# Expert tiles five to a step in four steps, and the output gates spread over three steps with six buffers

## The chip, the cores and the metric

The kernel runs on one core of one Trainium2 chip. The metric is the device time of one execution in microseconds (us). The core has five engines with a queue each: TensorE (PE, matrix multiplications; its weight loads are listed as PEld), VectorE (DVE), ScalarE (ACT), GpSimd (POOL) and SyncE (SP, which here only issues DMA transfers). They wait for each other by semaphores, and each works through its queue in the order of the program.

## The reference

The input is x, 16 sequences of 256 tokens with 128 features, all in float32. First each token is normalised over its features, xn = layernorm(x). Then two branches start from xn:

- Attention with 16 heads of 8 features: q, k and v come from dense weights plus a low-rank correction, s = q k^T / sqrt(8) + slope_h (i - j), causal mask, softmax, times v, and an output projection.
- A mixture of 8 experts: token by token the expert with the largest routing logit is chosen. The reference runs every expert over the tokens with the others' tokens set to zero, `h = relu(xi @ W1[i] + b1[i]); out += h @ W2[i] + b2[i]`, so that a token gets its own expert's output and a constant row from each of the others.

The result is x + attention(xn) * silu(experts(xn)).

## The kernel before, in words

There are 16 steps, i = 0 to 15, one to a sequence, and 6 turns to a step, g = 0 to 5. The attention's scores are cut into 11 units (pairs of heads by blocks of 64 rows); a turn has two units, the last turn one. Each engine's program is one loop over (i, g) with tables of places, such as `TILES_AT[i, g]`, that say what else is issued in a turn. The order within an engine is thus written out by hand; between engines only semaphores act.

In a turn TensorE multiplies the score units of sequence i and, up to step 13, the same units of sequence i + 2 for their row maxima. In turns 0, 2 and 4 it multiplies probabilities by values (`values`), in turn 1 it projects q and k of sequence i + 4 (`project`, up to step 11), in turn 2 it transposes the maxima of sequence i + 1 (`turn_max`), in turn 4 it projects the attention's output (`out_project`). ScalarE takes the exponentials; VectorE reduces the maxima (L819) and turns, divides and turns back the values of the sequence before (L1027 to L1045, "head turn" below); GpSimd splits the maxima into parts (`max_parts`, L579 to L587) and fills the values. SP copies the bf16 parts of q and k into the stacks that the scores read (`store_both`, `store_q`, `store_k`) and the maximum rows (`load_max_rows`); scores of turn 0 wait for those stacks (`stack_ready`, L1246).

The experts' part: tokens are sorted by expert into 39 tiles of 128 rows. GpSimd gathers a tile's rows with an indirect DMA (`fetch_rows`, L538); TensorE transposes four tiles at once (a quad, `turn_rows`, L1358), ScalarE copies them out and copies each tile's expert weights into one of three slots (L745). At place t of the list `TURNS` TensorE runs the hidden layer of tile t (`hidden`, L1366) and the output of tile t - 1 (`output`, L1374), VectorE takes the maximum with the bias (L1052) and adds the constant row (L1058), and one place later GpSimd scatters the rows back to DRAM (`scatter_y`, L560).

When all scatters have landed, SP loads the expert rows back in 8 chunks of 256 KB (`load_y`, L459). Per chunk ScalarE takes a tanh (L733), VectorE forms the gate (`gate_product`, L1064), multiplies by the attention's output and adds x (L1070, L1076), and SP stores it. `GATE_AT`, `PRODUCT_AT` and `GATED_AT` place these. The tanh goes into one of two buffers that lie in weight slots.

Before, tiles stand in turns 3, 4 and 5 of step 3 and then four to a step in turns 0, 2, 3 and 5; the last output is in turn (13,0), loads start in (13,2), the tanhs in (14,0).

Of the kernel before, what the change touches and what calls it, by code (L numbers as in the profile page):

```python
# [28 lines left out]
ALU = mybir.AluOpType  # L29
ACT = mybir.ActivationFunctionType  # L30
# [3 lines left out]
NB, T, D = 16, 256, 128  # L34
# [12 lines left out]
SLOT_TILES = (NB * T + E * (P - 1)) // P  # L47
# [34 lines left out]
NG = len(GROUPS)  # L82
# [9 lines left out]


ROWS_TURN = 3 * NG + 2
TILE_OFFSETS = (1, 2, 4, 5)
TURNS = [ROWS_TURN + 1 + t if t < 4 else ROWS_TURN - 1 + t // 4 * NG + TILE_OFFSETS[t % 4] for t in range(SLOT_TILES + 1)]
PLACES = [divmod(g, NG) for g in TURNS]
TILES_AT = {place: (t,) for t, place in enumerate(PLACES)}
SCATTER_TURNS = [n for n in range(ROWS_TURN + 3, TURNS[-1] + 1) if n % NG in (0, 2, 3, 5)] + [TURNS[-1]]
QUADS = (SLOT_TILES + 3) // 4  # L100
ROWS_PLACE = divmod(ROWS_TURN, NG)
TURN_AT = {PLACES[4 * q - 2]: q for q in range(2, QUADS)} | {ROWS_PLACE: 0, divmod(TURNS[4] - 1, NG): 1}
FETCH_AT = {divmod(ROWS_TURN - 4 + t, NG): (t,) for t in range(12)}
FETCH_AT |= {divmod(TURNS[4 * (t // 4) - 2] - (7, 6, 4, 3)[t % 4], NG): (t,) for t in range(12, SLOT_TILES)}
SECOND_LAYER_AT = {(0, 1): 0, (0, 3): 1, (0, 5): 2, (1, 0): 3, (1, 1): 4, (1, 2): 5, (1, 3): 6, (1, 4): 7}
FIRST_LAYER_AT = {(1, 5): (0,), (2, 0): (1, 2), (2, 1): (3,), (2, 2): (4,), (2, 3): (5,), (2, 4): (6, 7)}
KEEP_ROWS_AT = {(0, 2): 0, (0, 4): 1, (1, 0): 2, (1, 2): 3}
# [31 lines left out]

CHUNK = 4  # L140
CHUNKS = NT // CHUNK
FIRST_LOAD = TURNS[-1] + 2
LOAD_AT = {divmod(FIRST_LOAD + c, NG): c for c in range(CHUNKS)}
GATE_AT = {divmod(FIRST_LOAD + n, NG): c for c, n in enumerate((4, 5, 6, 8, 9, 10, 11, 12))}
PRODUCT_AT = {divmod(i * NG + g + 1, NG): c for (i, g), c in GATE_AT.items()}
GATED_AT = {divmod(FIRST_LOAD + n, NG): c for c, n in enumerate((6, 7, 8, 10, 12, 13, 14))}
STORE_AT = {divmod(i * NG + g + 1, NG): c for (i, g), c in GATED_AT.items()}


# [61 lines left out]
def program(nc, x, w_dense, lora, br, b1, w_experts, const_f32, const_bf16, const_rows, zero_rows, out):  # L211
# [14 lines left out]
    with ctx:  # L226
# [94 lines left out]
        w_slot = [w_slots[:, r] for r in range(3)]  # L321
# [8 lines left out]
        rt = xs_slot[:, :, :, :].rearrange("p r j d -> p (r j d)")[:, 0:3 * NT * E].rearrange("p (c n) -> p c n", c=3)  # L330
        y_slot = sb("y_slot", [P, 3, D])
        y_tok = xn_all
        gate_e = [w_slot[r][:, 0:CHUNK * D].rearrange("p (j d) -> p j d", d=D) for r in range(2)]


        names = """x_in0 x_in1 x_in2 x_in3 x_in4 dense_in ident_in constants_in masks_in later_in br_in b1_in b1_pad b1_spread nmax_r2 zero_src lora_ps w_eff_done first_layers_in second_layers_in
# [8 lines left out]
        S = {n: sem(n) for n in names}  # L345
# [3 lines left out]
        def wait(eng, name, value):  # L349

            if value > 0:
                eng.wait_ge(S[name], value)
# [44 lines left out]
        def _(sp):  # L397
# [110 lines left out]
            sp.dma_start(out_tiles[:, NT - 2:NT, :], y_tok[:, NT - 2:NT, :]).then_inc(S["stored"], 16)  # L508
            sp.wait_ge(S["stored"], (CHUNKS + 1) * 16)


        @block.gpsimd
        def _(pool):
# [97 lines left out]
            for i in range(NB):  # L611
                for g, units in enumerate(GROUPS):
# [5 lines left out]
                    for t in range(SLOT_TILES):  # L618
                        if SCATTER_TURNS[t] == i * NG + g:
                            if g in (0, 3):  # L620
# [13 lines left out]
        def _(act):  # L634
# [93 lines left out]
            def gate_tanh(c):  # L728

                tiles = slice(CHUNK * c, CHUNK * (c + 1))  # L730
                act.wait_ge(S[f"gathered{c}"], 16)
                wait(act, "gate_done", c - 1)
                act.activation(gate_e[c % 2], y_tok[:, tiles, :], ACT.Tanh, scale=0.5).then_inc(S["tanh_done"], 1)  # L733

            def turn_rows(q):
                bank, emptied = wait_act_full(act, "rows", q)
# [18 lines left out]
            for i in range(NB):  # L755
                for g, units in enumerate(GROUPS):
                    for u in units:
                        n, pairs, ln_u = lens(u)
# [40 lines left out]
        def _(dve):  # L799
# [260 lines left out]
            def gate_product(c):  # L1060

                tiles = slice(CHUNK * c, CHUNK * (c + 1))
                dve.wait_ge(S["tanh_done"], c + 1)
                dve.scalar_tensor_tensor(y_tok[:, tiles, :], gate_e[c % 2], 1.0, y_tok[:, tiles, :], ALU.add, ALU.mult).then_inc(S["gate_done"], 1)  # L1064

            def gated(c, tiles):

# [10 lines left out]
            for i in range(NB):  # L1078
                for g, units in enumerate(GROUPS):
# [44 lines left out]
                    if (i, g) in GATED_AT:  # L1124
                        c = GATED_AT[i, g]
# [10 lines left out]
            tiles = slice(NT - 2, NT)  # L1136
# [424 lines left out]
```

## Time and profile before

| | |
|---|---|
| median of 3 runs | 289.98 us (289.52 to 290.69) |
| profiled execution | 291.05 us |
| its span | 289.2 us |
| mean granted TensorE clock | 0.984 |
| PE busy | 269.1 us (93%) |
| DVE busy | 228.2 us (79%) |
| ACT busy | 185.8 us (64%) |
| POOL busy | 153.2 us (53%) |

The span runs from the first to the last instruction; the execution's own time includes what lies around it. Matmuls are pipelined, so a busy TensorE is not one at its peak. A step is found in TensorE's timeline by its first score units (64x256 multiplications on L1280); steps 5 to 11 begin 16.6 us apart, and step 12 begins at 237.17.

### The profile page before, as it was taken

Reading aid. Unit: us, or ns where it says so; the run is one execution under the profiler, and the core shown is the slowest. Engines: PE = TensorE matmul, PEld = TensorE weight load, DVE = VectorE, ACT = ScalarE, POOL = GpSimd, SP = SyncE. Lnnn points to the kernel's source line nnn. Section 1 sums busy time; section 2 is a strip of 40 time slices with the busy share of each in tenths; the row PEclk is TensorE's granted clock in tenths of the full one; section 3 lists DMA queues with packets and bytes.
Section 4 is the critical chain, followed back from the end, with each engine's and each line's share of the span. In section 5 each row is a group of like instructions: output and inputs, shape, how many; then the busy total and the mean of one; then the engine's idle time right before and its main releaser. Section 6 shows DMA issues by size and latency. Waiting matters only on the chain.

```text
span 289.2 us, 12795 instructions
## 1 busy us (share of the span) xinstructions
PE 269.1 (93%) x5196; PEld 204.1 (71%) x5196; DVE 228.2 (79%) x483; ACT 185.8 (64%) x331; POOL 153.2 (53%) x226
## 2 busy tenths in 40 slices
PE   8999999877998999999999999999999999979882
PEld 3546565545775788888788888888888888856551
DVE  3788999899988468686876859687785968677996
ACT  2345355555458668777777877777787776558960
POOL 3173384115447566867776676767667544463000
PEclk9999999999999799999999999999999999999978
DMA  4799664396644533231523633242424613118643
GB/s 133 200 242 211 141 173 133 93 282 191 193 145 115 134 101 86 72 102 52 136 58 104 149 88 86 59 120 62 117 70 99 147 51 89 38 45 239 167 142 110
DMA packets 52122, 35.98 MB, mean 124 GB/s; under 512 B 5240, under 2 KB 48504, under 8 KB 51936
## 3 DMA queue, kind: packets, MB, share of 16 engines
q1 hardware_dynamic: 47832, 28.90, 37.2%
q0 software_dynamic: 2496, 5.12, 7.0%
q10 hardware_dynamic: 1736, 1.15, 1.6%
q8 instruction: 42, 0.69, 1.0%
q14 instruction: 16, 0.13, 0.2%
HBM read 15.28 MB, written 6.75 MB: 76 GB/s over the span
## 4 chain that ended last, share of the span: by engine, by line
PE 72%; DVE 16%; issue 5%; POOL 2%; DMA 2%; SPq 1%; ACT 1%; POOLq 0%; DVEq 0%; ACTq 0%
PE bank L1366 14%; PE bank L1374 12%; PE bank L1280 12%; PE bank L1331 11%; DVE row_max L819 4%; PE bank L1190 4%; PE bank L1288 4%; PE bank L1164 3%; PE bank L1350 3%; PE bank L1260 2%; PE bank L1358 2%; DVE w_slots L984 1%; PE bank L1183 1%; DMA xs_slot<-normalised_rows,from_row 1%; DVE xn_all L1064 1%
## 5 line engine op out<-in xcount | busy, mean ns | idle before, releaser
L819 DVE TENSOR_REDUCE row_max<-bank 128x2 f32<-128x512 f32 (+3 forms) x176 | 105.4, 626 | 18.8 <-PE bank L1268 16.2
L763 ACT ACTIVATE probs<-bank 128x512 f32<-128x512 f32 (+1 forms) x176 | 89.5, 558 | 45.0 <-PE bank L1288 43.9
L1280 PE MATMUL bank<-qk_stack 64*64 64x64 bf16 (+3 forms) x1024 | 61.6, 238 | 5.3 <-ACT probs L763 2.4
L1260 PE MATMUL bank<-qk_stack 64*64 64x64 bf16 (+3 forms) x1024 | 61.6, 237 | 1.0 <-DMA qk_stack<-parts 0.7
L560 POOL DMA_INDIRECT expert_rows<-y_slot,token_of x39 | 38.7, 991 | 35.8 <-PE bank L1366 21.4
L538 POOL DMA_INDIRECT xs_slot<-normalised_rows,from_row x39 | 39.7, 1019 | 22.7 <-PE bank L1288 15.3
L1280 PEld LDWEIGHTS bank<-qk_stack 64*64 64x64 bf16 x1024 | 34.8, 109 | 22.6 <-issue 10.6
L1331 PE MATMUL bank<-probs,v_diag 128*32 128x64 f32 (+3 forms) x1024 | 46.0, 309 | 1.1 <-issue 0.9
L745 ACT ACTIVATE w_slots<-w_all 128x1156 f32 x39 | 45.5, 1167 | 2.3 <-issue 1.5
L1366 PE MATMUL bank<-xsT_slot,w_slots 128*128 128x128 f32 x312 | 44.5, 286 | 0.2 <-issue 0.2
L1288 PE MATMUL bank<-cb 64*64 64x128 bf16 (+2 forms) x352 | 44.0, 245 | 0.0
L1268 PE MATMUL bank<-cb 64*64 64x128 bf16 (+2 forms) x352 | 43.2, 242 | 0.0
L1052 DVE TENSOR_TENSOR hT<-bank,w_slots 128x512 f32<-128x512 f32 x39 | 27.0, 691 | 19.6 <-PE bank L1366 19.5
L1374 PE MATMUL bank<-w_slots,hT 128*128 128x128 f32 x312 | 41.3, 275 | 0.0
L1366 PEld LDWEIGHTS bank<-xsT_slot,w_slots 128*128 128x128 f32 x312 | 38.0, 192 | 3.1 <-issue 0.8
L1374 PEld LDWEIGHTS bank<-w_slots,hT 128*128 128x128 f32 x312 | 38.0, 192 | 0.1
L1260 PEld LDWEIGHTS bank<-qk_stack 64*64 64x64 bf16 x1024 | 33.6, 107 | 5.6 <-issue 4.2
L1331 PEld LDWEIGHTS bank<-probs,v_diag 128*32 128x32 f32 x1024 | 24.8, 110 | 12.3 <-issue 1.9
L525 POOL TENSOR_TENSOR parts<-rem,parts 128x512 bf16<-128x512 f32 x15 | 17.5, 1165 | 17.2 <-ACT parts L664 16.9
L1288 PEld LDWEIGHTS bank<-cb 64*64 64x64 bf16 x352 | 20.2, 109 | 0.0
L1164 PE MATMUL bank<-zeros 128*128 128x512 bf16 x54 | 17.3, 438 | 2.5 <-DVE xs_slot L963 1.5
L1268 PEld LDWEIGHTS bank<-cb 64*64 64x64 bf16 x352 | 19.6, 108 | 0.0
(132 smaller groups left out, 346.6 us busy)
## 6 DMA issues: line engine op xcount, KB each, us to landing
qk_stack<-parts SPq DMA_DIRECT2D x120, 64.0 KB, 2.1
qk_stack<-parts SPq DMA_DIRECT2D x32, 128.0 KB
w_all<-w_experts SPq DMA_DIRECT2D x16, 256.0 KB, 3.5
x_all<-x SPq DMA_DIRECT2D x7, 512.0 KB, 5.7
normalised_rows<-xn_all SPq DMA_DIRECT2D x4, 512.0 KB, 4.2
xn_all<-expert_rows SPq DMA_DIRECT2D x8, 256.0 KB, 4.7
out<-xn_all SPq DMA_DIRECT2D x7, 256.0 KB, 2.8
xs_slot<-normalised_rows,from_row POOLq DMA_INDIRECT x39, 3.6
```

Of the source, the lines that this page charges most:

```text
L538: pool.indirect_dma_start(xs_slot[:, q % 2, t % 4, :], None, xn_dram[:, :], bass.IndirectOffsetOnAxis(from_row[:, t:t + 1], axis=0)).then_ ...
L560: pool.indirect_dma_start(y_dram[:, :], bass.IndirectOffsetOnAxis(token_of[:, t:t + 1], axis=0), y_slot[:, t % 3, :], None).then_inc(S[f"y ...
L745: act.activation(w_slot[t % 3], w_all[:, bass.ds(e, 1), :].rearrange("p o f -> p (o f)"), ACT.Copy).then_inc(S["w_done"], 1)
L763: act.activation(probs[:, m % PROBS, 0:w], bank[:, 0:w], ACT.Exp).then_inc(emptied, 1)
L819: dve.tensor_reduce(row_max[b % 2][:, n, pairs[0]:pairs[-1] + 1], bank[:, 0:ln_u * len(pairs)].rearrange("p (c k) -> p c k", k=ln_u), AX.X ...
L1260: pe.matmul(bank[to, c * ln_u:(c + 1) * ln_u], q[rows, p, n * BLK:(n + 1) * BLK], k[rows, p, 0:(n + 1) * BLK], start=(c == 0), stop=False, ...
L1268: last = pe.matmul(bank[to, 0:ln_u * len(pairs)].rearrange("p (c k) -> p c k", k=ln_u)[:, :, n * BLK:], ident_b[rows, rows], mask_qk[rows] ...
L1280: pe.matmul(bank[rows, c * ln_u:(c + 1) * ln_u], k[rows, p, kb * BLK:(kb + 1) * BLK], q[rows, p, kb * BLK:], start=(c == 0), stop=False, s ...
L1288: last = pe.matmul(bank[rows, 0:ln_u * len(pairs)].rearrange("p (c k) -> p c k", k=ln_u)[:, :, 0:BLK], ident_b[rows, rows], mask_kq[rows]. ...
L1331: last = pe.matmul(pv_bank[32 * j:32 * j + 32, half * T + kb * BLK:(half + 1) * T], v_diag[b % 2][:, kb, p, :], probs[:, (b * NU + w) % PR ...
L1366: last = pe.matmul(bank[:, c * P:(c + 1) * P], w_slot[t % 3][:, c * P:(c + 1) * P], xsT_slot[:, t // 4 % 2, t % 4, :], start=(c == 0), sto ...
L1374: last = pe.matmul(bank[:, 0:D], hT[:, t % 2, c, :], w_slot[t % 3][:, W2 + c * D:W2 + (c + 1) * D], start=(c == 0), stop=(c == NC_H - 1))
```

## The change

Tiles stand in turns 1, 2, 4 and 5 of steps 4, 9, 10 and 11, and in turns 1 to 5 of steps 5 to 8. The last place is (11,5). A quad is transposed two places ahead of its first tile, by `TURN_AT`, which takes its places from `TURNS`: quad 1 moves from (4,1) to (4,0), quad 2 from (4,5) to (4,4), quad 3 from (5,5) to (5,3), quad 9 from (11,5) to (10,4). The gathers of tiles 0 to 11 keep their places; those from 12 on stand at most one to a turn, and four to seven turns before their quad's transposition, where that leaves room. A scatter stands one turn after its output. The loads start in (12,1), the tanhs stand in (12,4) to (14,4), the gated products in (14,2) to (15,4), and six buffers for the tanh lie in the three weight slots.

```diff
-TILE_OFFSETS = (1, 2, 4, 5)
-TURNS = [ROWS_TURN + 1 + t if t < 4 else ROWS_TURN - 1 + t // 4 * NG + TILE_OFFSETS[t % 4] for t in range(SLOT_TILES + 1)]
+FOUR_TILES, FIVE_TILES, FIVE_STEPS = (1, 2, 4, 5), (1, 2, 3, 4, 5), (5, 6, 7, 8)
+TURNS = [ROWS_TURN + 1 + t for t in range(4)] + [i * NG + g for i in range(4, 12) for g in (FIVE_TILES if i in FIVE_STEPS else FOUR_TILES)]
+assert len(TURNS) == SLOT_TILES + 1
...
-SCATTER_TURNS = [n for n in range(ROWS_TURN + 3, TURNS[-1] + 1) if n % NG in (0, 2, 3, 5)] + [TURNS[-1]]
+SCATTER_TURNS = [n + 1 for n in TURNS[1:-1]] + [TURNS[-1]]
...
-FETCH_AT |= {divmod(TURNS[4 * (t // 4) - 2] - (7, 6, 4, 3)[t % 4], NG): (t,) for t in range(12, SLOT_TILES)}
+LAST_FETCH = ROWS_TURN - 4 + 11
+for t in range(12, SLOT_TILES):
+    LAST_FETCH = max(LAST_FETCH + 1, TURNS[4 * (t // 4) - 2] - (7, 6, 5, 4)[t % 4])
+    FETCH_AT[divmod(LAST_FETCH, NG)] = (t,)
...
+GATES = 6
...
-GATE_AT = {divmod(FIRST_LOAD + n, NG): c for c, n in enumerate((4, 5, 6, 8, 9, 10, 11, 12))}
+GATE_AT = {(12, 4): 0, (12, 5): 1, (13, 1): 2, (13, 2): 3, (13, 4): 4, (13, 5): 5, (14, 2): 6, (14, 4): 7}
...
-GATED_AT = {divmod(FIRST_LOAD + n, NG): c for c, n in enumerate((6, 7, 8, 10, 12, 13, 14))}
+GATED_AT = {(14, 2): 0, (14, 3): 1, (14, 4): 2, (15, 0): 3, (15, 2): 4, (15, 3): 5, (15, 4): 6}
...
-        gate_e = [w_slot[r][:, 0:CHUNK * D].rearrange("p (j d) -> p j d", d=D) for r in range(2)]
+        gate_e = [w_slot[r][:, h * CHUNK * D:(h + 1) * CHUNK * D].rearrange("p (j d) -> p j d", d=D) for r in range(3) for h in range(2)]
...
-                wait(act, "gate_done", c - 1)
-                act.activation(gate_e[c % 2], y_tok[:, tiles, :], ACT.Tanh, scale=0.5).then_inc(S["tanh_done"], 1)
+                wait(act, "gate_done", c + 1 - GATES)
+                act.activation(gate_e[c % GATES], y_tok[:, tiles, :], ACT.Tanh, scale=0.5).then_inc(S["tanh_done"], 1)
...
-                dve.scalar_tensor_tensor(y_tok[:, tiles, :], gate_e[c % 2], 1.0, y_tok[:, tiles, :], ALU.add, ALU.mult).then_inc(S["gate_done"], 1)
+                dve.scalar_tensor_tensor(y_tok[:, tiles, :], gate_e[c % GATES], 1.0, y_tok[:, tiles, :], ALU.add, ALU.mult).then_inc(S["gate_done"], 1)
```

`ROWS_TURN` is 20, the turn (3,2); `NG` is 6; `SLOT_TILES` is 39.

## Rows read from the trace of the kernel before

**Rows 1.** Stretches (steps 5, 12 to 15, tail): busy PE, PEld, DVE, ACT, POOL; clock; DMA.
```profile
121.30:137.87 16.57, 16.57 (x323) 13.80 (x322) 12.42 (x24) 12.54 (x21) 12.19 (x16) 1.00 0.33 87
237.17:252.70 15.53, 15.19 (x314) 12.79 (x313) 11.81 (x23) 9.82 (x17) 6.39 (x11) 1.00 0.28 75
252.70:263.05 10.35, 8.71 (x259) 6.29 (x258) 7.77 (x16) 5.55 (x12) 4.80 (x9) 1.00 0.25 74
263.05:271.19 8.14, 7.37 (x166) 5.34 (x164) 7.06 (x12) 7.26 (x17) 2.58 (x6) 1.00 0.77 216
271.19:283.26 12.07, 10.10 (x188) 6.40 (x184) 11.62 (x20) 8.73 (x18) 0.00 (x0) 0.86 0.56 160
283.26:289.20 5.94, 0.71 (x4) 0.52 (x4) 3.52 (x8) 0.00 (x0) 0.00 (x0) 0.81 0.38 107
```

**Rows 2.** Timeline of PE, turns (4,3) to (4,5): start, duration, line, operands [idle].
```profile
113.56 0.27 PE L1280 MATMUL bank<-qk_stack 64*64 64x192 bf16 x2
...
114.13 1.16 PE L1366 MATMUL bank<-xsT_slot,w_slots 128*128 128x128 f32 x8
115.12 1.06 PE L1374 MATMUL bank<-w_slots,hT 128*128 128x128 f32 x8
116.11 0.24 PE L1280 MATMUL bank<-qk_stack 64*64 64x128 bf16 x2
...
118.33 0.22 PE L1280 MATMUL bank<-qk_stack 64*64 64x64 bf16 x2
```

**Rows 3.** The gathered rows' tile: time of a gather to its landing.
```profile
DMA to landing us min/median/max: 2.8/3.6/4.3
```

**Rows 4.** Timelines of PE and POOL, steps 3 and 4.
```profile
94.04 0.33 PE L1358 MATMUL bank<-cf,xs_slot 128*128 128x128 f32 x1 [1.19 <-DMA xs_slot<-normalised_rows,from_row]
...
104.96 0.87 PE L1331 MATMUL bank<-probs,v_diag 128*32 128x128 f32 x32
...
102.65 0.99 POOL L538 DMA_INDIRECT xs_slot<-normalised_rows,from_row  x1 [3.02 <-PE bank L1288]
...
114.33 0.98 POOL L538 DMA_INDIRECT xs_slot<-normalised_rows,from_row  x1 [0.31 <-PE bank L1288]
```

**Rows 5.** Timeline of SP's queue, step 12.
```profile
235.69 0.65 SPq L412 DMA_DIRECT2D qk_stack<-zero_rows  x1
...
241.39 0.61 SPq L386 DMA_DIRECT2D qk_stack<-parts  x1
```

**Rows 6.** DMA issues: all, then 258.5 to 259, then 260.6 to 262; last, landing.
```profile
qk_stack<-parts SPq DMA_DIRECT2D x120, 64.0 KB, 2.1
...
xn_all<-expert_rows SPq DMA_DIRECT2D x1, 256.0 KB, 2.7
...
xn_all<-expert_rows SPq DMA_DIRECT2D x3, 256.0 KB, 4.6
```

**Rows 7.** Timeline of DVE, steps 14 and 15.
```profile
264.65 0.72 DVE L1027 STREAM_TRANSPOSE o_turned<-bank 128x512 f32<-128x512 f32 x1 [0.73 <-PE bank L1331]
...
266.61 1.64 DVE L1064 SCALAR_TENSOR_TENSOR xn_all<-w_slots,xn_all 128x512 f32<-128x512 f32 x2
268.18 0.68 DVE L1070 TENSOR_TENSOR xn_all<-xn_all,xnT_all 128x512 f32<-128x512 f32 x1
...
269.50 0.68 DVE L1064 SCALAR_TENSOR_TENSOR xn_all<-w_slots,xn_all 128x512 f32<-128x512 f32 x1
270.11 0.68 DVE L1070 TENSOR_TENSOR xn_all<-xn_all,xnT_all 128x512 f32<-128x512 f32 x1
```

**Rows 8.** Timeline of PE, steps 14 and 15.
```profile
266.20 1.07 PE L1331 MATMUL bank<-probs,v_diag 128*32 128x256 f32 x16
...
268.82 0.41 PE L1280 MATMUL bank<-qk_stack 64*64 64x128 bf16 x8 [0.37 <-ACT probs L763]
...
270.70 0.44 PE L1280 MATMUL bank<-qk_stack 64*64 64x64 bf16 x16
...
281.36 0.44 PE L1280 MATMUL bank<-qk_stack 64*64 64x64 bf16 x16
```

## The prediction

> **What bounds the kernel now.** I read the stretch table by step first, then TensorE's timeline turn by turn, then the timelines of GpSimd, SP and VectorE where the change moves something past them. The table gives the regime of each step [rows 1]. In step 5, which stands for steps 5 to 11, TensorE is busy 16.57 us of 16.57: it sets the pace, and no wait on it is hidden. From step 13 on this ends: 8.71 us busy of 10.35. Steps 14 and 15 belong to VectorE, which is busy 11.62 of 12.07 us in step 15; behind them lies a serial tail of 5.94 us. The change therefore trades between two regimes: what it adds to steps 4 to 8 is paid in full on TensorE, and what it takes from steps 12 to 15 is worth only what the next limit there leaves. I write turn (i, g) for turn g of step i, and count times behind step 12 from its start, called T12; before it is 237.17, so T12 to the end of the span is 289.20 - 237.17 = 52.0 us.
>
> **Tiles moved forward.** By the lists, before step 12 TensorE ran the hidden layers of tiles 0 to 34 and the outputs of 0 to 33; now it runs 0 to 38 of both: 4 hidden layers and 5 outputs more. In turn (4,3) a hidden layer takes 115.12 - 114.13 = 0.99 us and an output 116.11 - 115.12 = 0.99 [rows 2]. With TensorE full, 9 x 0.99 = 8.9 us later at T12. In the five-tile steps VectorE (12.42 us busy in step 5) gains a relu and an addition, about 1 us; ScalarE (12.54) a weight copy, 1.2 us; both stay under the 16.57 + 1.98 = 18.6 us that such a step lasts [rows 1, 2], so they cost nothing. GpSimd has 12.19 us busy there [rows 1] and gets up to two gathers and one scatter more, at 1.0 us [rows 4] and a 0.3 us gap each: some 16 to 17 of 18.6 us. I cost it at nothing, as the maximum's parts still end about a microsecond ahead of their transposition; a rival takes this up.
>
> **Two waits on gathers.** Transposing a quad of gathered rows waits for its last gather, and a gather takes 2.8 to 4.3 us to land, median 3.6 [rows 3]. That TensorE really stalls on it is seen in step 3, where the fourth transposition stood idle for 1.19 us at 94.04 [rows 4].
> Quad 2 is now transposed in turn (4,4), one turn after its last gather (tile 11), whose place in (4,3) hasn't changed and is held by a wait for that turn's scores. The gather began at 114.33, when the turn had begun at 113.56: 0.77 us in [rows 2, 4]. So it lands 0.77 + 3.6 = 4.4 us after (4,3) begins. But (4,3) loses its tile and shrinks to 114.13 - 113.56 = 0.57 us, and (4,4) needs 118.33 - 116.11 = 2.22 us before the transposition [rows 2]: TensorE stands there at 2.8 us. Wait: 1.6 us (0.8 to 2.3 at the ends of the landing). Behind it on TensorE stands everything.
> Quad 1 moves from turn (4,1) to (4,0). Its last gather starts at 102.65 in both kernels and lands at 106.25 by the median; TensorE is through with the values that precede it at 104.96 + 0.80 = 105.76 [rows 4]. Wait: 0.5 us (0 to 1.2). Quad 3 comes two turns behind its last gather, both with tiles, and I find 0.5 us to spare; later quads have four turns. Together 2.1 us, with ends of 0.8 and 3.5. TensorE reaches T12 at 237.2 + 8.9 + 2.1 = 248.2.
>
> **Step 12 without tiles.** It now holds only scores and maxima, some 7.6 us on TensorE (15.53 less four tiles of 1.98). What is late next is SP's queue. Step 13 opens by waiting for all copies of sequence 15's queries and keys, and their last two are issued by SP in (12,4). Before, SP issued nine transfers from 235.69 to 242.0, 6.3 us, 0.7 each on the whole [rows 5], and step 13 began only at 252.70. It can begin when the last exponential of step 11 is through; with no transposition and no hidden layer behind that, it is about 0.3 us before T12 instead of 1.5. So: nine transfers until T12 + 6.0; then the change puts loads 0 and 1 of the expert rows, the maximum rows of sequence 13 and load 2 ahead, 4 x 0.6, until 8.4; the last copy is issued at 9.0 and lands 2.1 us later [rows 6] at 11.1, or, if it needs the 4.6 us of the loads in a crowd [rows 6], at 13.6. I take 11.5, near the row of its own kind. The change's load 0 leaves at 6.0, lands 2.7 us on [rows 6], and lets the first tanh and product end at 10.0 on VectorE; that is the low end for VectorE's start into step 13.
> The Trainium skill, "DMA: Bandwidth & Descriptors", section "Queues, rings and completion order", says that SP owns one ring on each DMA engine and that descriptors are taken in ring order. The rows agree: a load alone lands in 2.7 us, three in a crowd in 4.6. By that rule the copies land with load 2, about 7.8 + 4.6 = 12.4 (an estimate), and the sum would be 0.9 us worse than with 11.5.
>
> **Steps 13 to 15, on VectorE.** First maximum at 11.5 + 0.35 = 11.85. Step 13's maxima and head turn: 7.77 busy, a short addition for the last tile left in [rows 1]. Products 1 to 5 at 0.61 (269.50 to 270.11): 3.05. Head turn of 13: 266.61 - 264.65 = 1.96. Three gated-and-add pairs at 1.32 (268.18 to 269.50): 3.96. Products 6 and 7: 1.22. Pair 3: 1.32 [rows 7]. That makes 31.1, when the values of sequence 14 can be turned, 0.7 us. From there TensorE needs 270.70 - 266.20 less a 0.37 us wait in it = 4.1 us to the last score unit, and 283.26 - 281.36 = 1.9 to the last turn of values [rows 1, 8]: 37.8. The tail adds 5.94: 43.8 in place of 52.0, a gain of 8.2 us. If VectorE starts step 13 at the low end, 10.0, it is 10.1; at the high end, 13.6 + 0.35, it is 6.1. The six gate buffers take away ScalarE's wait for an old product; it would come back only if a product were six chunks late.
>
> **Sum.** 8.9 + 2.1 - 8.2 = +2.8 us. The profiled execution took 291.05 us, 1.85 around its span of 289.20, and lies 1.07 above the median of 289.98. So 293.9 against the profiled one, **292.8 us** against the median. The ends: 8.9 + 0.8 - 10.1 = -0.4 and 8.9 + 3.5 - 6.1 = +6.3.
>
> **Rivals.**
> A wash: the gathers land early and the copies before VectorE is done with product 0, sum between -0.4 and +1.4, about 290.5. For it: the copies landed in 2.1 us in all other steps. Against: quad 2 waits 0.8 us even for the quickest gather.
> Faster: VectorE's own queue alone sets step 12. Place: the start of step 13. If copies and chunk 0 both land by T12 + 8, because SP is quicker through its queue than 6.3 us, the first maximum of step 13 comes at 8.1 (0.35 and 7.77, with product 0 late but harmless) in place of 11.85, 3.75 us sooner: -0.9, or -2.2 with the short gather waits, about 288. It decides from T12 + 8 downward. For it: nothing but that queue stands between. Against: six microseconds of issues that begin only when step 11's last exponential is done.
> Slower still: TensorE's clock falls after one of the new waits. In step 15, where TensorE waited, the granted clock averaged 0.86; in step 13, with 1.6 us of waiting, it stayed at 1.00 [rows 1]. A fall of that size over one such step, 0.14 x 12.07 us, is 1.7 us: about 294.5.
> GpSimd over full: if the parts of the maximum came 1.5 us later than I place them, steps 6 to 8 would each lose about 0.5 us on TensorE: 294.
> That the tiles don't end in step 11 is excluded by the list of turns: its last place is (11,5).
>
> **How the numbers follow.** About 0.5% (1.45 us) is what a measurement of this kernel can tell from no change. Chances: my forecast 0.46, the wash 0.27, the faster case 0.16, the clock 0.07, GpSimd 0.04. The likeliest has its own range of 291 to 295. The range of 288.5 to 296.0 takes in the wash, the ends of the sum and most of the clock case, and leaves out the better half of the faster case and the worst sums of bounds. Slower 0.58: most of the forecast, the clock, GpSimd and the upper edge of the wash; same 0.27; faster 0.15.
>
> **What would show it.** Right: an idle stretch on TensorE before the transposition in (4,4), released by the gather; steps 5 to 8 at about 18.6 us; T12 about 11 us later than before; TensorE idle for some 4 us at the start of step 13 until a copy of queries and keys lands; T12 to the end 43 to 44 us. Wrong: no wait in (4,4); step 13 starting less than 9 us after step 12; five-tile steps much under or over 18.6 us; VectorE with gaps in step 14.

## The result and the profile after

The changed kernel takes 295.09 us (median of 10 runs, 292.58 to 296.88), the kernel before 290.70 us in the same comparison (10 runs). The ratio is 1.0142, with a 95% interval of 1.0100 to 1.0184: slower by some 4.1 us. The forecast was +2.8 us and 292.8 us: the sign is right, and the time lies 2.3 us above it, of which 0.7 is the kernel before itself (290.70 instead of 289.98). It lies inside the stated range of 288.5 to 296.0, and just outside the 291 to 295 that the likeliest case was given. The profiled execution took 296.19 us for a span of 294.3 us, so it lies 1.1 us above the median of its kernel; that matters below.

All lines of the program stand five further down than before (score units of step i: L1285; transposition of a quad: L1363; loads: L464). Each step is found in TensorE's timeline by its first score units. The stretches of after that answer to [rows 1] (step 5, steps 12 to 15, tail; columns as there, and the last is GB/s):

```profile
124.56:142.74 18.18, 18.18 (x338) 15.67 (x338) 13.31 (x26) 13.73 (x22) 14.19 (x18) 1.00 0.34 90
247.02:260.89 13.87, 7.67 (x249) 5.46 (x249) 9.01 (x17) 7.23 (x15) 5.07 (x13) 0.91 0.55 151
260.89:270.71 9.82, 9.44 (x248) 6.93 (x249) 8.88 (x17) 6.63 (x15) 1.04 (x1) 0.77 0.40 112
270.71:278.99 8.28, 7.75 (x166) 5.32 (x164) 8.09 (x14) 7.14 (x17) 3.06 (x6) 1.00 0.14 38
278.99:288.46 9.47, 8.35 (x188) 5.62 (x184) 8.53 (x16) 6.66 (x14) 0.00 (x0) 1.00 0.69 196
288.46:294.30 5.84, 0.71 (x4) 0.52 (x4) 3.34 (x8) 0.00 (x0) 0.00 (x0) 0.86 0.32 93
```

The last row begins 0.18 us behind VectorE's last turn of values (288.28), with which the tail of before begins. Step 5 grew from 16.57 to 18.18 us and is still all TensorE. Step 4 has five tiles too, since tile 3 keeps its place in (4,0): it lasts 20.21 us instead of 17.01, a wait included. Step 12 lasts 13.87 us and TensorE is busy in 7.67 of them. The steps behind it are shorter. Two lengths sum it up, and I use them for all kernels, since the start of step 4 itself varies by 2 us between executions (102.1 to 104.5 in the traces of this case). From step 4 to step 12 (4 to 12 below): 237.17 - 104.29 = 132.9 before, 247.02 - 104.35 = 142.7 after, +9.8. From step 12 to the end (12 to end below): 52.0 before, 294.3 - 247.02 = 47.3 after, -4.7. Together +5.1, the difference of the two profiled spans.

TensorE's timeline, after, for the places that answer to [rows 2, 4, 8]: the transpositions of quads 1 and 2, a tile in turn (5,1) and one in (5,2), and the opening of step 13:

```profile
105.03 0.87 PE L1336 MATMUL bank<-probs,v_diag 128*32 128x128 f32 x32
105.83 0.66 PE L1363 MATMUL bank<-cf,xs_slot 128*128 128x128 f32 x4
...
118.48 0.49 PE L1363 MATMUL bank<-cf,xs_slot 128*128 128x128 f32 x3
119.93 0.33 PE L1363 MATMUL bank<-cf,xs_slot 128*128 128x128 f32 x1 [0.96 <-DMA xs_slot<-normalised_rows,from_row]
...
127.69 1.05 PE L1371 MATMUL bank<-xsT_slot,w_slots 128*128 128x128 f32 x8
128.58 1.06 PE L1379 MATMUL bank<-w_slots,hT 128*128 128x128 f32 x8
...
131.24 1.16 PE L1371 MATMUL bank<-xsT_slot,w_slots 128*128 128x128 f32 x8
132.23 1.06 PE L1379 MATMUL bank<-w_slots,hT 128*128 128x128 f32 x8
...
260.89 0.42 PE L1285 MATMUL bank<-qk_stack 64*64 64x256 bf16 x2 [5.22 <-DMA qk_stack<-parts]
```

In (4,0) the values end and the transposition of quad 1 follows at once: no wait. In (4,4) three of four transpositions run, and the fourth stands 0.96 us for its gather. A hidden layer takes 0.99 us in (5,2), as before, and 0.89 in (5,1), where it follows other float32 work. Step 13 opens after 5.22 us of waiting for the last copies of sequence 15's queries and keys.

What SP did in that time (its queue in step 12, which answers to [rows 5]):

```profile
246.72 0.65 SPq L417 DMA_DIRECT2D qk_stack<-zero_rows  x1
...
252.95 0.61 SPq L391 DMA_DIRECT2D qk_stack<-parts  x1
253.69 2.07 SPq L464 DMA_DIRECT2D xn_all<-expert_rows  x2
255.80 0.62 SPq L428 DMA_DIRECT2D qk_stack<-nmaxT  x1
256.47 0.44 SPq L464 DMA_DIRECT2D xn_all<-expert_rows  x1
256.95 0.55 SPq L385 DMA_DIRECT2D qk_stack<-parts  x1
257.55 0.60 SPq L391 DMA_DIRECT2D qk_stack<-parts  x1
```

Nine transfers from 246.72 to 253.56, then two loads, the maximum rows, a third load, and only then the last two copies. The last begins at 257.55, 10.5 us behind T12, and step 13 starts 3.34 us after that.

VectorE's timeline, after, from step 12 to the tail (answers to [rows 7]):

```profile
257.95 0.69 DVE L1069 SCALAR_TENSOR_TENSOR xn_all<-w_slots,xn_all 128x512 f32<-128x512 f32 x1 [1.52 <-ACT w_slots L738]
261.71 1.29 DVE L824 TENSOR_REDUCE row_max<-bank 128x2 f32<-128x512 f32 x2 [3.06 <-PE bank L1273]
262.92 0.68 DVE L1069 SCALAR_TENSOR_TENSOR xn_all<-w_slots,xn_all 128x512 f32<-128x512 f32 x1
...
274.76 1.04 DVE L1075 TENSOR_TENSOR xn_all<-xn_all,xnT_all 128x512 f32<-128x512 f32 x1
...
281.63 0.71 DVE L1032 STREAM_TRANSPOSE o_turned<-bank 128x512 f32<-128x512 f32 x1
...
288.28 0.72 DVE L1032 STREAM_TRANSPOSE o_turned<-bank 128x512 f32<-128x512 f32 x1 [0.66 <-PE bank L1336]
```

The first product is long done (257.95) when VectorE stands 3.06 us for TensorE; from 261.71 on it runs without a gap to the tail. So behind step 12 the chain is: SP's queue, landing of the copies, first scores, VectorE. The clock fell in the wait, as these two-microsecond stretches show (columns as in the stretch table):

```profile
256.00:258.00 2.00, 0.00 (x0) 0.00 (x0) 0.48 (x2) 0.71 (x2) 1.04 (x4) 1.00 0.57 163
258.00:260.00 2.00, 0.00 (x0) 0.00 (x0) 0.65 (x1) 0.93 (x2) 0.71 (x2) 0.63 0.75 214
260.00:262.00 2.00, 1.11 (x24) 0.96 (x24) 0.29 (x1) 0.27 (x1) 0.00 (x0) 0.50 0.92 277
262.00:264.00 2.00, 2.00 (x52) 1.60 (x48) 1.92 (x4) 0.86 (x2) 0.21 (x1) 0.50 1.05 297
264.00:266.00 2.00, 2.00 (x52) 1.51 (x48) 2.00 (x5) 1.62 (x4) 0.83 (x1) 0.67 0.29 69
266.00:268.00 2.00, 1.88 (x64) 1.22 (x56) 1.97 (x5) 1.95 (x6) 0.00 (x0) 1.00 0.01 4
```

TensorE had done nothing from 255.67 on; the granted clock went to 0.50, the lower of its two levels (1.2 GHz), before 260, stayed there through the first four microseconds of step 13, and was back at 1.00 by 266.

### The profile page after: what moved, and what is told of

Read it like the earlier page. It is cut to its first block, busy times and chain, and to the rows that moved or that the text cites. A ratio compares the mean times of both kernels' runs of the same rounds, so it can differ in the third digit from the quotient of the medians.

```text
span 294.3 us, 12789 instructions
## 1 busy us (share of the span) xinstructions
PE 267.5 (91%) x5196; PEld 205.4 (70%) x5196; DVE 226.9 (77%) x483; ACT 186.6 (63%) x331; POOL 154.2 (52%) x226
## 4 chain that ended last, share of the span: by engine, by line
PE 56%; DVE 10%; issue 9%; SPq 6%; POOL 6%; DMA 6%; ACT 5%; ACTq 0%; POOLq 0%; another core or an unknown queue 0%; DVEq 0%
PE bank L1336 10%; PE bank L1371 10%; PE bank L1285 9%; PE bank L1379 9%; ACT probs L768 3%; DMA qk_stack<-parts 3%; PE bank L1293 3%; POOL xs_slot L543 3%; PE bank L1195 3%; DVE row_max L824 3%; PE bank L1355 2%; PE bank L1265 2%; SPq L385 2%; POOL expert_rows L565 1%; DVE rem L868 1%
## 5 line engine op out<-in xcount | busy, mean ns | idle before, releaser
L1285 PE MATMUL bank<-qk_stack 64*64 64x64 bf16 (+3 forms) x1024 | 62.2, 238 | 13.5 <-DMA qk_stack<-parts 8.7
L1265 PE MATMUL bank<-qk_stack 64*64 64x64 bf16 (+3 forms) x1024 | 63.2, 239 | 1.0 <-DMA qk_stack<-parts 0.6
L1285 PEld LDWEIGHTS bank<-qk_stack 64*64 64x64 bf16 x1024 | 34.6, 108 | 29.9 <-issue 16.7
L543 POOL DMA_INDIRECT xs_slot<-normalised_rows,from_row x39 | 38.5, 986 | 19.0 <-issue 11.7
L1336 PE MATMUL bank<-probs,v_diag 128*32 128x64 f32 (+3 forms) x1024 | 46.2, 311 | 0.6 <-issue 0.4
L1293 PE MATMUL bank<-cb 64*64 64x128 bf16 (+2 forms) x352 | 44.3, 244 | 0.0
L1273 PE MATMUL bank<-cb 64*64 64x128 bf16 (+2 forms) x352 | 43.8, 244 | 0.0
L1371 PE MATMUL bank<-xsT_slot,w_slots 128*128 128x128 f32 x312 | 43.0, 281 | 0.2 <-issue 0.2
L1265 PEld LDWEIGHTS bank<-qk_stack 64*64 64x64 bf16 x1024 | 33.6, 108 | 5.7 <-issue 4.1
L1336 PEld LDWEIGHTS bank<-probs,v_diag 128*32 128x32 f32 x1024 | 25.6, 113 | 11.6 <-issue 1.3
L551 POOL TENSOR_TENSOR v_diag<-x_all,cf 128x512 f32<-128x512 f32 x16 | 17.9, 1120 | 5.3 <-PE bank L1336 5.0
L1293 PEld LDWEIGHTS bank<-cb 64*64 64x64 bf16 x352 | 20.6, 110 | 0.1
L1273 PEld LDWEIGHTS bank<-cb 64*64 64x64 bf16 x352 | 20.0, 109 | 0.1
```

The costliest lines, as they stand in the source:

```text
L543: pool.indirect_dma_start(xs_slot[:, q % 2, t % 4, :], None, xn_dram[:, :], bass.IndirectOffsetOnAxis(from_row[:, t:t + 1], axis=0)).then_ ...
L1265: pe.matmul(bank[to, c * ln_u:(c + 1) * ln_u], q[rows, p, n * BLK:(n + 1) * BLK], k[rows, p, 0:(n + 1) * BLK], start=(c == 0), stop=False, ...
L1273: last = pe.matmul(bank[to, 0:ln_u * len(pairs)].rearrange("p (c k) -> p c k", k=ln_u)[:, :, n * BLK:], ident_b[rows, rows], mask_qk[rows] ...
L1285: pe.matmul(bank[rows, c * ln_u:(c + 1) * ln_u], k[rows, p, kb * BLK:(kb + 1) * BLK], q[rows, p, kb * BLK:], start=(c == 0), stop=False, s ...
L1293: last = pe.matmul(bank[rows, 0:ln_u * len(pairs)].rearrange("p (c k) -> p c k", k=ln_u)[:, :, 0:BLK], ident_b[rows, rows], mask_kq[rows]. ...
L1336: last = pe.matmul(pv_bank[32 * j:32 * j + 32, half * T + kb * BLK:(half + 1) * T], v_diag[b % 2][:, kb, p, :], probs[:, (b * NU + w) % PR ...
```

## The experiments

Theory A, from the above: step 13 is held by the place of the last copies in SP's queue, so the gates' loads cost what the moved tiles should have brought. Rivals: B, VectorE sets the steps behind 12 whatever SP does; C, the spread of the gates is what costs, not the queue; D, the fallen clock. A second question was which part of the +9.8 us belongs to the wait in (4,4). The expectations letter their rivals run by run; A to D in the text between them are those of this list. Each run has one trace, so that differences between traces are differences between single executions; the ratios come from several of each kernel.

**1. The loads behind the copies.** Three turns later for the loads, and the tanhs later with them.

```diff
-LOAD_AT = {divmod(FIRST_LOAD + c, NG): c for c in range(CHUNKS)}
-GATE_AT = {(12, 4): 0, (12, 5): 1, (13, 1): 2, (13, 2): 3, (13, 4): 4, (13, 5): 5, (14, 2): 6, (14, 4): 7}
+LOAD_AT = {divmod(FIRST_LOAD + 3 + c, NG): c for c in range(CHUNKS)}
+GATE_AT = {(13, 0): 0, (13, 1): 1, (13, 2): 2, (13, 4): 3, (13, 5): 4, (14, 0): 5, (14, 2): 6, (14, 4): 7}
```

> The changed kernel with the eight loads three turns later (from turn (12,4), so behind the last copies of sequence 15's queries and keys in SP's queue) and the first six tanhs one to two turns later. Theory A (the wait of 5.2 us at the start of step 13 is SP's queue: nine copies, then loads 0 to 2 and the maximum rows, then the last two copies): the last copies are issued about 2.3 us sooner and land without the loads, step 13 starts 10 to 10.5 us after step 12 in place of 13.9, the idle time ahead of it falls from 5.2 to about 2 us, and the time falls by 2.5 to 3.5 us against the changed kernel, to +0.2 to +0.6% against the kernel before. Rival B (the loads' share of the DMA engines doesn't matter, only the late start of the nine copies does): less than 1.5 us of the 13.9 goes, time within 1 us of the changed kernel. Rival C (VectorE sets the pace behind step 12 whatever SP does): step 13 earlier, the end of the span no earlier.

Measured: 292.07 us, ratio 1.0089 (1.0056 to 1.0122). SP's last copy, then TensorE's opening of step 13, which began at 244.89 + 10.40:

```profile
252.32 1.07 SPq L391 DMA_DIRECT2D qk_stack<-parts  x1
```

```profile
255.29 0.30 PE L1285 MATMUL bank<-qk_stack 64*64 64x256 bf16 x2 [1.75 <-DMA qk_stack<-parts]
```

The copy is issued at T12 + 7.4 instead of 10.5, step 13 starts at T12 + 10.4 instead of 13.9, the wait falls from 5.22 to 1.75 us, and 12 to end from 47.3 to 43.7. The tanhs and products come later than in the changed kernel and the end comes sooner: this speaks for A and against B. The place of the copies came as expected, the time did not: the ratio was to be +0.2 to +0.6% and is +0.9%. By the ratios the gain over the changed kernel is 0.5%, from two comparisons whose intervals overlap, where the traces of the two single executions differ by 3.6 us behind T12.

**2. The copies on two queues.** The loads stay; sequence 15's four copies of keys are issued by ScalarE at (12,0), and its last copy of queries moves up in SP's queue from (12,4) to (12,1).

```diff
+                    if (i, g) == (NB - 4, 0):
+                        for part in range(3):
+                            store_k(act, NB - 1, part)
...
-                        store_k(sp, i + 3, 0)
+                        if i + 3 < NB - 1:
+                            store_k(sp, i + 3, 0)
...
```

> The changed kernel with sequence 15's four key copies issued by ScalarE at the start of step 12 and its last query copy moved up to (12,1); the loads stay where the change put them. Theory A (SP's serial issue): SP has seven issues ahead of load 0 in place of nine, nothing of sequence 15 behind the loads; step 13 starts about 9 us after step 12, idle time ahead of it 1 to 1.5 us, and the time falls by about 4 us against the changed kernel, to within 0.3% of the kernel before. Rival B (the landing of the copies is slow because the loads share the engines): the copies go out earlier but the maximum rows of sequence 13, behind loads 0 and 1, then hold step 13 until 11 us or later; gain 2 us or less. Rival D (ScalarE pays: 2.4 us of issues ahead of its exponentials): step 12 itself grows by 1 to 2 us.

Measured: 290.81 us, ratio 1.0036 (1.0008 to 1.0065). ScalarE's queue and TensorE's opening of step 13 (step 12 began at 246.00; lines stand seven further down here):

```profile
245.10 2.83 ACTq L391 DMA_DIRECT2D qk_stack<-parts  x4
```

```profile
256.01 0.30 PE L1292 MATMUL bank<-qk_stack 64*64 64x256 bf16 x2 [1.11 <-DMA qk_stack<-nmaxT]
```

Step 13 starts at T12 + 10.0, a microsecond later than expected. It is now released by the maximum rows of sequence 13, which stand behind loads 0 and 1; these began at 251.49, when the last scatter had landed (4.73 us after its issue at 246.68). And 12 to end is 42.7 us, 4.6 less than in the changed kernel with every load, tanh and product at its place. That is A by itself: the queue, not the spread.

**3. The gates as before.** The tiles moved, loads and gates at their old turns.

```diff
-FIRST_LOAD = TURNS[-1] + 2
+FIRST_LOAD = 13 * NG + 2
...
-GATE_AT = {(12, 4): 0, (12, 5): 1, (13, 1): 2, (13, 2): 3, (13, 4): 4, (13, 5): 5, (14, 2): 6, (14, 4): 7}
+GATE_AT = {divmod(FIRST_LOAD + n, NG): c for c, n in enumerate((4, 5, 6, 8, 9, 10, 11, 12))}
...
-GATED_AT = {(14, 2): 0, (14, 3): 1, (14, 4): 2, (15, 0): 3, (15, 2): 4, (15, 3): 5, (15, 4): 6}
+GATED_AT = {divmod(FIRST_LOAD + n, NG): c for c, n in enumerate((6, 7, 8, 10, 12, 13, 14))}
```

> The tiles moved as in the change, but loads, tanhs, products and gated products at the turns of the kernel before (loads from (13,2)); six buffers stay. Theory A (spreading the gates costs more at the start of step 13 than it saves in VectorE's queue): step 12 starts at the same 247 us, step 13 starts 9.5 to 10 us later, steps 13 to 15 and the tail take 34 us as before, the span ends near 291: 3 us faster than the changed kernel, +0.5% against the kernel before. Rival E (the spread is worth what VectorE's sum says, 5 products of 0.6 us out of steps 14 and 15 and more): the time is equal to the changed kernel's or slower.

Measured: 291.77 us, ratio 1.0083 (1.0055 to 1.0110). TensorE opens step 13 at T12 + 10.2:

```profile
254.30 0.30 PE L1285 MATMUL bank<-qk_stack 64*64 64x256 bf16 x2 [1.54 <-DMA qk_stack<-parts]
```

12 to end is 44.7 us. Without any early load, 12 to end is already 7.3 us shorter than before. The spread at its best (run 2: 42.7) is worth 2 us more by the traces and 0.5% by the ratios (1.0036 against 1.0083); run 2 has the copies on two queues besides, but its step 13 opens only 0.2 us sooner behind T12. As the change placed it, the spread costs 2.6 us by the traces and 0.6% by the ratios (1.0142 against 1.0083, from two comparisons); +0.5% had been expected for this run. So C is right that the spread as placed costs, and A names why.

**4. Quad 2 one turn later**, at (4,5), the rest as changed.

```diff
-TURN_AT = {PLACES[4 * q - 2]: q for q in range(2, QUADS)} | {ROWS_PLACE: 0, divmod(TURNS[4] - 1, NG): 1}
+TURN_AT = {PLACES[4 * q - (1 if q == 2 else 2)]: q for q in range(2, QUADS)} | {ROWS_PLACE: 0, divmod(TURNS[4] - 1, NG): 1}
```

> The changed kernel with quad 2 transposed in turn (4,5), one turn later, ahead of tile 7. Theory A: the idle 0.96 us ahead of its fourth transposition in (4,4) goes, nothing else moves, and step 5 starts about 1 us sooner; time 0.3% below the changed kernel's, +1.0 to +1.2% against the kernel before. Rival F (the wait only moves: GpSimd or the next gather holds quad 3 in (5,3) instead): an idle stretch of 0.5 us or more appears in (5,3) and the time stays.

Measured: 294.41 us, ratio 1.0151 (1.0110 to 1.0193). The wait in (4,4) is gone; step 4 lasts 19.14 us instead of 20.21, and 4 to 12 is 141.5 instead of 142.7. So the wait costs 1.1 us by the traces; the times, for which +1.0 to +1.2% had been expected, can't tell that from nothing. No wait has come up in (5,3) in its place. This execution shows something else. SP's queue and TensorE's opening of step 13 (step 12 began at 245.76):

```profile
251.82 1.06 SPq L464 DMA_DIRECT2D xn_all<-expert_rows  x2
...
254.80 0.60 SPq L391 DMA_DIRECT2D qk_stack<-parts  x1
```

```profile
258.43 0.30 PE L1285 MATMUL bank<-qk_stack 64*64 64x256 bf16 x2 [4.02 <-DMA qk_stack<-parts]
```

With the same order of issues, the last copy leaves at T12 + 9.0, where the forecast had it, and not at 10.5: two loads took 1.06 us to issue here and 2.07 in the profile of after. But step 13 opens 3.63 us after that. In run 8, which has the same order too, the two loads took 2.11 us to issue, the last copy began at T12 + 10.5 and step 13 opened 3.03 us later. So a slow issue is a part of some executions (two of these three), for a reason that stays open; the late landing is in all three.

**5. All three repairs at once**: copies on two queues, quad 2 later, loads from (12,3), the first three tanhs a turn or so later. The diff shows the tables; the copies are those of run 2 and the place of quad 2 that of run 4.

```diff
-LOAD_AT = {divmod(FIRST_LOAD + c, NG): c for c in range(CHUNKS)}
-GATE_AT = {(12, 4): 0, (12, 5): 1, (13, 1): 2, (13, 2): 3, (13, 4): 4, (13, 5): 5, (14, 2): 6, (14, 4): 7}
+LOAD_AT = {divmod(12 * NG + 3 + c, NG): c for c in range(CHUNKS)}
+GATE_AT = {(12, 5): 0, (13, 0): 1, (13, 1): 2, (13, 2): 3, (13, 4): 4, (13, 5): 5, (14, 2): 6, (14, 4): 7}
```

> The copies of sequence 15 on two queues as in the run before, quad 2 one turn later, and the loads from turn (12,3), so that the maximum rows of sequence 13 go ahead of them; the first two tanhs one turn later. Theory A (SP's order alone held step 13): the last idle time ahead of step 13, 1.1 us behind the maximum rows, goes; step 13 starts 9 to 9.5 us after step 12, VectorE sets the pace from there, step 12 to the end takes 41.5 to 42 us in place of 42.7, the wait in (4,4) is gone as well; time 2 us below the run with split copies, -0.2 to -0.5% against the kernel before. Rival C (VectorE's queue is the limit already): step 13 earlier by 1 us, the end of the span no earlier; +0.1% or more.

Measured: 290.32 us, ratio 0.9983 (0.9939 to 1.0026), which can't be told from the kernel before. Step 13 starts at T12 + 9.0 without a wait, as A has it, but then lasts 11.04 us, against 8.66 in run 2, and 12 to end is 44.5 us instead of the 41.5 to 42 expected. ScalarE and TensorE in step 13:

```profile
254.99 0.63 ACT L742 ACTIVATE w_slots<-xn_all 128x512 f32<-128x512 f32 x1 [1.49 <-DMA xn_all<-expert_rows]
```

```profile
256.25 0.30 PE L1292 MATMUL bank<-qk_stack 64*64 64x256 bf16 x2 [0.90 <-ACT probs L775]
257.74 0.27 PE L1292 MATMUL bank<-qk_stack 64*64 64x192 bf16 x2 [0.59 <-ACT probs L775]
```

A tanh stands 1.49 us in ScalarE's queue for its chunk, the exponentials stand behind it, and TensorE behind those. The wait left SP's queue and went to ScalarE's.

**6 and 7. Fewer five-tile steps.** Run 5 with five tiles in steps 6 to 8 and the last output in (12,0); then with five tiles in steps 7 and 8 and the last places in (12,0) and (12,1), so that an output (then a hidden layer and an output more) moves back behind T12. The diff is run 7's; run 6 has (6, 7, 8) and (0,).

```diff
-FOUR_TILES, FIVE_TILES, FIVE_STEPS = (1, 2, 4, 5), (1, 2, 3, 4, 5), (5, 6, 7, 8)
-TURNS = [ROWS_TURN + 1 + t for t in range(4)] + [i * NG + g for i in range(4, 12) for g in (FIVE_TILES if i in FIVE_STEPS else FOUR_TILES)]
+FOUR_TILES, FIVE_TILES, FIVE_STEPS = (1, 2, 4, 5), (1, 2, 3, 4, 5), (7, 8)
+TURNS = [ROWS_TURN + 1 + t for t in range(4)] + [i * NG + g for i in range(4, 12) for g in (FIVE_TILES if i in FIVE_STEPS else FOUR_TILES)] + [12 * NG + g for g in (0, 1)]
```

> As the run beside it, with three five-tile steps (6 to 8) and the last output alone in turn (12,0). Theory A (a tile costs its whole TensorE time before step 12 and little behind it, where VectorE and SP set the pace): step 12 starts 1 us sooner (an output of 0.99), and is longer by less than 0.5 us, as TensorE has some 2 us of room there; 0.1 to 0.3% faster than its neighbour. Rival G (a tile costs the same wherever it stands): the same time within 0.2 us from the start of step 4 to the end.

> As the run before it, with two five-tile steps (7 and 8), tile 38's hidden layer and tile 37's output in (12,0) and the last output in (12,1). Theory A: step 12 starts 3 us sooner than with no tile behind it (a hidden layer and two outputs), is longer by 0.5 to 1.5 us because TensorE's 7.6 us become 10.6, and the loads start about 2 us later in their step; 0.4 to 0.7% faster than the run without tiles in step 12. Rival H (the loads and gates set the end): what step 12 wins is lost again in steps 13 and 14, where tanhs wait for their chunks.

Measured: run 6 290.89 us, ratio 1.0019 (0.9983 to 1.0054); run 7 289.29 us, ratio 0.9952 (0.9920 to 0.9985). From step 4 to 12: 141.6 in run 5, 140.1 in run 6, 138.8 in run 7, so three operations less ahead of T12 give 2.85 us, 0.95 each on the mean, near the forecast's 0.99 (by the single traces 1.5 for the first and 1.3 for the other two). Run 6 pays it back, and isn't the 0.1 to 0.3% faster than run 5 that was expected: TensorE stands 1.25 us in step 12 for the parts of the maximum from GpSimd, and 12 to end is 46.1. Run 7 has the ScalarE wait of run 5, twice:

```profile
253.40 0.63 ACT L742 ACTIVATE w_slots<-xn_all 128x512 f32<-128x512 f32 x1 [1.09 <-DMA xn_all<-expert_rows]
...
255.59 0.63 ACT L742 ACTIVATE w_slots<-xn_all 128x512 f32<-128x512 f32 x1 [0.59 <-DMA xn_all<-expert_rows]
```

Step 13 lasts 11.80 us and 12 to end 46.2, and still this kernel is 0.5% quicker than the one before (0.3% by the ratios against run 5, where 0.4 to 0.7% had been expected). The rival H of its expectation is partly right: 12 to end was 44.5 us in run 5.

**8. The clock kept up.** The changed kernel with 20 multiplications by zeros on TensorE ahead of step 13's wait (a single execution).

```diff
+                    if b == 13:
+                        max_bank, max_full = begin_vec("max", b + 2, u)
+                        warm(20, max_bank)
```

> The changed kernel with 20 multiplications of zeros (128x512, whose results nobody reads) on TensorE ahead of step 13's wait, so that TensorE is busy through most of the idle 5 us. Theory A with the fall of the clock as a part of the loss: the granted clock stays at 1.00 through steps 12 and 13, step 13 shortens from 9.8 to about 9 us, the rest stays. Rival (the clock costs nothing, as VectorE sets the pace there): clock at 1.00, step 13 as long as before within 0.2 us.

Measured: 295.68 us. The granted clock stayed at 1.00 through the opening of step 13:

```profile
258.00:260.00 2.00, 1.90 (x9) 0.68 (x7) 0.40 (x1) 0.69 (x2) 0.55 (x1) 1.00 0.70 201
260.00:262.00 2.00, 1.69 (x64) 1.48 (x68) 1.15 (x2) 1.09 (x2) 0.00 (x0) 1.00 1.04 308
```

Step 13 lasts 9.54 us instead of 9.82, and 12 to end 47.1 instead of 47.3. That is little, but VectorE's timeline shows that this execution lost something else:

```profile
260.85 1.29 DVE L824 TENSOR_REDUCE row_max<-bank 128x2 f32<-128x512 f32 x2 [2.45 <-PE bank L1273]
262.06 1.56 DVE L1069 SCALAR_TENSOR_TENSOR xn_all<-w_slots,xn_all 128x512 f32<-128x512 f32 x1
```

The first maximum comes 0.54 us behind the opening instead of 0.82, and then a product takes 1.56 us that took 0.68 in the profile of after; the reason stays open. From the opening of step 13 to the end it is 293.9 - 260.31 = 33.6 us against 33.4 in after; without the 0.88 us of that product it would be 32.7 (an estimate). Run 2, with loads, tanhs and products at the same turns and the clock at 1.00 through step 13, took 288.7 - 256.01 = 32.7. So D is a part of the loss: the clock did fall, further than forecast, and by these two readings cost some 0.7 us, not the rest of it.

**9 and 10. The tanhs later.** Run 7 with the eight tanhs from (13,0) on, and from (13,2) on.

```diff
-GATE_AT = {(12, 5): 0, (13, 0): 1, (13, 1): 2, (13, 2): 3, (13, 4): 4, (13, 5): 5, (14, 2): 6, (14, 4): 7}
+GATE_AT = {(13, 0): 0, (13, 1): 1, (13, 2): 2, (13, 4): 3, (13, 5): 4, (14, 0): 5, (14, 2): 6, (14, 4): 7}   # run 9
+GATE_AT = {(13, 2): 0, (13, 3): 1, (13, 4): 2, (13, 5): 3, (14, 0): 4, (14, 1): 5, (14, 2): 6, (14, 4): 7}   # run 10
```

> The kernel of x7_last_two_in_step12 with the eight tanhs later: at (13,0), (13,1), (13,2), (13,4), (13,5), (14,0), (14,2), (14,4) in place of (12,5), (13,0) to (13,2), (13,4), (13,5), (14,2), (14,4). In x7 ScalarE stood 1.09 and 0.59 us before the first two tanhs for their chunks, and TensorE 0.99 and 1.29 us behind it in step 13, which lasted 11.80 us. Theory (a tanh placed ahead of its chunk's landing holds up the exponentials, and these hold up TensorE): the first tanh now stands at about 253.7, the chunk landed at 253.4, so at most one short wait is left; step 13 lasts 9.5 to 10.5 us, step 12 to the end 44.7 to 45.5 instead of 46.2, time 288 to 288.7, ratio to before about 0.991. Rival (VectorE sets the steps 13 to 15, with the products coming later its work only moves): step 13 gets shorter, but step 12 to the end stays at 46 us, ratio 0.995 as in x7.

> The kernel of x7_last_two_in_step12 with the tanhs later still: at (13,2), (13,3), (13,4), (13,5), (14,0), (14,1), (14,2), (14,4). Theory: no wait of ScalarE for a chunk is left, step 13 lasts 9 to 9.5 us, but the products come later and stand closer together; step 12 to the end 44 to 45 us, ratio 0.988 to 0.991. Rival (VectorE sets the steps): 46 us or more from step 12 to the end, because the products missing in step 13 now stand in step 14; ratio 0.995 or above.

Measured: run 9 286.84 us against 289.58 before, ratio 0.9921 (0.9886 to 0.9955); run 10 288.10 us, ratio 0.9956 (0.9929 to 0.9984). ScalarE in run 9, where the first tanh finds its chunk there and the second waits 0.23 us:

```profile
252.88 0.63 ACT L742 ACTIVATE w_slots<-xn_all 128x512 f32<-128x512 f32 x1
...
254.71 0.63 ACT L742 ACTIVATE w_slots<-xn_all 128x512 f32<-128x512 f32 x1 [0.23 <-DMA xn_all<-expert_rows]
```

Step 13 lasts 9.04 us (11.80 in run 7), and 12 to end is 43.9 us (46.2). By the traces the theory of run 5 holds, and the gain is larger than I expected (44.7 to 45.5). By the times, 0.9952 and 0.9921 come from two comparisons and their intervals overlap. In run 10 the rival is partly right: step 13 is short too (9.20), but VectorE waits 0.50 us ahead of the step's last maximum, with products left to do later, and 12 to end is 44.7:

```profile
261.18 0.69 DVE L831 TENSOR_REDUCE row_max<-bank 128x8 f32<-128x512 f32 x1 [0.50 <-PE bank L1280]
```

Run 9 is the best kernel of the case: 4 to 12 costs 138.6 - 132.9 = 5.7 us, 12 to end gives 52.0 - 43.9 = 8.1, together -2.4, and the ratio says -2.3.

## Why the prediction was right, and where it was off

**The tiles: right.** Nine operations at 0.99 were to cost 8.9 us. 4 to 12 grew by 9.8, of which the wait in (4,4) takes 0.96 and a wait for an exponential just ahead of it 0.20: 8.6 are left. The small rest has its row: in turn (i,1) a hidden layer costs 0.89. Runs 5 to 7 give 0.95 per operation when three are taken out.

**The gather waits: one right in place and too large, one wrong.** Quad 2 waited in (4,4) as forecast, 0.96 us, or 1.16 with the exponential, against 1.6, inside the ends of 0.8 to 2.3. The gather was on time: it began at 116.13, 0.76 us behind (4,3) at 115.37, and TensorE went on 3.80 us after that, against a median landing of 3.6. But TensorE stood there at 118.97, 3.6 us behind (4,3) and not 2.8: three of the four transpositions (0.49 us) and the exponential's wait run while the fourth gather is under way, which the sum had left out. Quad 1 in (4,0) was forecast at 0.5 and waited nothing (105.83 directly behind 105.03 + 0.80). Quad 3 had room, as said. So T12 came 1.2 us earlier than the sum had it: 9.8 in place of 11.0.

**The start of step 13: right mechanism, mis-sized term.** "nine transfers until T12 + 6.0; then ... 4 x 0.6, until 8.4; the last copy is issued at 9.0 and lands 2.1 us later". In the profile of after the nine ended at T12 + 6.5, the four took 3.4 us instead of 2.4, and step 13 opened 3.34 us after the last copy's start, not the 2.5 that I took: 0.54 + 0.99 + 0.84 = 2.37 us, which is 13.87 against 11.5. The first two parts, the slow issue, come in some executions (run 8) and not in others (run 4, whose last copy left at T12 + 9.0 exactly). The third is there in run 4 again (3.63). Of the 3.34 the landing itself is 2.89 us by the chain of work that ended last (run 4: 3.18), where the sum had 2.1; TensorE starts 0.45 us behind it in both. So the term that failed is the opening of step 13 behind the loads, 3.0 to 3.6 us from the last copy's start in after and runs 4 and 8 instead of 2.5, with 1.5 us of slow issue ahead of it in two of the three. I had a median of 2.1 us for copies with no such load ahead and 4.6 for loads in a crowd, and chose "near the row of its own kind"; a copy behind three loads of 256 KB is not of that kind. How much of the landing the loads account for is not settled: without a load ahead it was 2.52 us in run 1 and 2.58 in run 3, but there the last copy's own issue took 1.07 and 1.12 us instead of 0.60.

The Trainium skill, "DMA: Bandwidth & Descriptors", section "Queues, rings and completion order", has descriptors of one ring taken in order, and the forecast had set that rule beside its own sum. The trace agrees: load 2 began at 256.47 and landed 3.5 us later, at 260.0, and the last copy landed right behind it, at 257.55 + 2.89 = 260.4. In run 4 it was the same: load 2 at 253.60 + 3.9 = 257.5, the last copy at 254.80 + 3.18 = 258.0. That the copies land with load 2 was thus the better reading of the two that the forecast held side by side.

**Steps 13 to 15: right, 1.1 us short.** From the opening of step 13 to the end the forecast was 43.8 - 11.5 = 32.3 us; it was 33.4. The first maximum came 0.82 us after the opening instead of 0.35, and from there to the head turn of sequence 14 VectorE took 281.63 - 261.71 = 19.9 us against 19.25 (31.1 - 11.85). In run 2, with the clock up, the opening to the end took 32.7 us: some 0.7 of the 1.1 goes with the fallen clock. A multiplication of 1.04 instead of 0.68 us at 274.76 is most of the remainder; runs 2, 4 and 8 have it too. The rest, through TensorE to the end, was 12.67 us against 12.64.

**The sum.** 4 to 12: -1.2. Step 13: +2.4. Behind it: +1.1. That is +2.3 on the forecast of +2.8, and the two profiled spans differ by 5.1. The medians differ by 4.4 us, and the ratio says 4.1: the profiled execution of after lies 1.1 us above its median, that of before 0.35. That the time stayed inside the stated range is partly luck: the errors have different signs, and with the gather waits as large as forecast, 295.09 would have been some 296.3.

**The signs and the rivals.** The wait in (4,4), the length of the five-tile steps and the wait at the start of step 13 (5.2 us for "some 4") came; T12 moved by 9.8 us instead of about 11, and T12 to the end is 47.3 us, not 43 to 44. The wash didn't come; it needed copies landing before VectorE was through with product 0, and that was done at 258.64, 2.25 us before step 13 opened. The faster case had its decisive place right (the start of step 13) and needed T12 + 8; run 2 shows what it would have given: even at T12 + 10.0 the loss shrinks to 0.36%. The clock fell as that rival said, to 0.50 through four microseconds of step 13, but by runs 2 and 8 it cost some 0.7 us and not 1.7: VectorE, not TensorE, paced most of that stretch (8.88 us busy of 9.82 in step 13). GpSimd was busy 14.2 of 18.2 us in step 5, and steps 6 to 8 lasted 18.7, 18.9 and 18.3; no stall on the maximum's parts is seen in them.

## What to carry to other kernels

Work that is moved forward doesn't only need room on its engine: what it releases earlier (here eight loads) enters queues at another place, and a short transfer on which the next step waits must be put ahead of them or on another queue. Price a landing by the row whose neighbours in the queue are alike, not by the median of all transfers of that kind. An instruction that waits for a transfer belongs behind the transfer's landing in its engine's order, since everything behind it on that engine waits too; a turn too early cost 2.2 us here from step 12 to the end (run 7 against 9), a turn or two too late 0.8 (run 10 against 9), each from two single executions.

## What the runs showed that I had not expected

- SP's issue of the same transfers varies between executions: two loads of 256 KB behind nine transfers took 2.07 us in the profile of after, 2.11 in run 8 and 1.06 in run 4.
- A 64 KB copy behind three loads landed 2.89 us after its issue began in the profile of after and 3.18 in run 4, in both about 0.5 us behind the last of the loads; the median landing of such copies was 2.1 us before [rows 6].
- Four copies issued by ScalarE took 2.83 us (run 2), about 0.7 each, and TensorE waited only 0.39 us for an exponential behind them in step 12.
- Half the granted clock over four microseconds of TensorE's work cost some 0.7 us (run 2, and run 8 less its slow product; single executions); VectorE was busy in 8.88 of that step's 9.82 us.
